# One signal for each exponential, and one wait for each transpose, in the attention steps of a gated block

## The edit

Each exponential increments `probs_ready`, so the semaphore counts heads and not groups. Each transpose waits for the count of its own head. The reciprocal waits for 16 counts a step instead of 4. The order of the work on every engine stays, as do all buffers.

```diff
                 for v in range(HQ):
                     h = q * HQ + v
                     ins = act.activation(probs[:, q, v, :], bank[q][:, v * P:(v + 1) * P], ACT.Exp,
                                          bias=negmax[:, b.par, h:h + 1], accum_out=rsum[:, b.par, h:h + 1])
-                ins.then_inc(probs_ready, 1)
+                    ins.then_inc(probs_ready, 1)
...
             def reciprocal(b):
 
-                dve.wait_ge(probs_ready, b.n * 4 + 4)
+                dve.wait_ge(probs_ready, b.n * H + H)
...
             def transpose_probs(b, q):
-                pe.wait_ge(probs_ready, b.n * 4 + (q + 1))
                 for v in range(HQ):
+                    pe.wait_ge(probs_ready, b.n * H + q * HQ + v + 1)
                     ins = pe.transpose(bank[4 + q % 2][:, v * P:(v + 1) * P], probs[:, q, v, :], ident)
                 ins.then_inc(probs_transposed, 1)
```

## The program it belongs to

```python
qh = _split_heads(q @ wq_w.T + wq_b)        # q is layernorm(x), k and v are ctx
kh = _split_heads(k @ wk_w.T + wk_b)
vh = _split_heads(v @ wv_w.T + wv_b)
logits = jnp.einsum('bhqd,bhkd->bhqk', qh, kh) / np.sqrt(DEPTH) + mask
attn = jax.nn.softmax(logits, axis=-1)
out = jnp.einsum('bhqk,bhkd->bhqd', attn, vh)
...
x = x + jnp.tanh(g_xattn[0]) * (out @ dense_w.T + dense_b)
x = x + jnp.tanh(g_ffn[0]) * moe(layernorm(x))
```

## Where the time went without the edit

| | |
|---|---|
| time, median of 3 runs | 484.23 us (484.14 to 485.39) |
| the profiled execution's own time | 488.7 us |
| its span in the trace | 486.8 us |
| TensorE matmuls (PE) busy | 462.1 us, 95% of the span |
| TensorE weight loads (PEld) busy | 371.3 us, 76% |
| VectorE (DVE) busy | 351.3 us, 72% |
| ScalarE (ACT) busy | 314.2 us, 65% |
| GpSimd (POOL) busy | 304.5 us, 63% |
| granted TensorE clock, mean | 0.986 of full speed |
| chain that ended last, by engine | PE 80%, ACT 6%, issue 4%, DVE 4%, DMA 3% |
| transposes of the probabilities (L1555) in that chain | 11% |
| exponentials (L851) in that chain | 5% |

### One profiled run, no edit

How to read it: one execution, slowest core, us unless ns; L and a number is a source line. 1 busy time by engine, 2 the same in 40 slices (tenths; PEclk the granted TensorE clock), 3 DMA queues, 4 the chain that set the end, 5 groups by cost and what they waited for, 6 DMA issues and landing times.

```text
span 486.8 us, 16417 instructions
## 1 busy us (share of the span) xinstructions
PE 462.1 (95%) x4775; PEld 371.3 (76%) x4775; DVE 351.3 (72%) x1128; ACT 314.2 (65%) x1481; POOL 304.5 (63%) x668
## 2 busy tenths in 40 slices
PE   8999999999999999999999998888799999999991
PEld 4888888888888888888888886776689998555540
DVE  3678999898898898998998987664345544555640
ACT  2589899889899898898898897341223322244340
POOL 5475577686776776777777676574556565445321
PEclk9899999999999999999999999998999999999997
DMA  7263566312212212212111272389778888899700
GB/s 238 78 217 134 145 179 158 54 40 47 51 37 45 52 33 52 46 32 65 34 44 36 68 213 73 92 234 290 227 222 265 259 253 247 299 300 280 243 9 7
DMA packets 38765, 65.68 MB, mean 135 GB/s; under 512 B 12457, under 2 KB 27055, under 8 KB 38704
## 3 DMA queue, kind: packets, MB, share of 16 engines
q1 hardware_dynamic: 26272, 35.33, 26.4%
q10 hardware_dynamic: 7424, 19.60, 12.6%
q0 software_dynamic: 5008, 10.01, 7.2%
HBM read 55.84 MB, written 9.99 MB: 135 GB/s over the span
## 4 chain that ended last, share of the span: by engine, by line
PE 80%; ACT 6%; issue 4%; DVE 4%; DMA 3%; POOL 1%; POOLq 0%; ACTq 0%; DVEq 0%
PE bank L1555 11%; PE bank L1624 10%; PE bank L1475 9%; PE bank L1466 8%; PE bank L1614 6%; ACT arena L851 5%; PE bank L1547 5%; PE bank L1508 5%; PE bank L1563 5%; PE bank L1692 5%; PE bank L1489 5%; PE bank L1610 2%; PE bank L1453 2%; PE bank L1542 2%; DMA g_rows<-token_rows,fetch_idx 2%
## 5 line engine op out<-in xcount | busy, mean ns | idle before, releaser
L851 ACT ACTIVATE arena<-bank,negmax 128x128 f32<-128x128 f32 x512 | 179.6, 403 | 13.0 <-DVE negmax L1129 13.0
L851 ACT ACTIVATION_READ_ACCUMULATOR arena<-bank,negmax 128x1 f32 x512 | 124.2, 243 | 0.0
L1129 DVE TENSOR_REDUCE negmax<-bank 128x4 f32<-128x512 f32 x128 | 84.5, 682 | 9.9 <-PE bank L1547 8.9
L1555 PE MATMUL bank<-C,arena 128*128 128x128 f32 x512 | 78.9, 277 | 1.7 <-ACT arena L851 1.2
L604 POOL DMA_INDIRECT out<-g_out,g_name x39 | 39.2, 1006 | 64.9 <-DVE g_name L1084 47.4
L809 ACT ACTIVATE hid_t<-bank,w_ring 128x128 f32<-128x128 f32 x100 | 28.5, 369 | 72.6 <-PE bank L1466 52.3
L1624 PE MATMUL bank<-arena 128*128 128x128 f32 x512 | 71.6, 283 | 0.4 <-ACT arena L877 0.2
L1555 PEld LDWEIGHTS bank<-C,arena 128*128 128x128 f32 x512 | 60.5, 141 | 12.2 <-ACT arena L851 2.4
L1624 PEld LDWEIGHTS bank<-arena 128*128 128x128 f32 x512 | 62.7, 193 | 8.0 <-issue 7.0
L1095 DVE SCALAR_TENSOR_TENSOR g_out<-bank,g_name,g_out 128x256 f32<-128x256 f32 x39 | 18.8, 483 | 59.8 <-PE bank L1475 24.6
L859 ACT ACTIVATE arena<-bank 128x512 f32<-128x512 f32 x64 | 40.8, 638 | 24.6 <-PE bank L1555 24.3
(11 more groups left out here) (179 smaller groups left out, 997.9 us busy)
## 6 DMA issues: line engine op xcount, KB each, us to landing
w_ring<-w1b ACTq DMA_DIRECT2D x15, 642.0 KB
w_ring<-w1b ACTq DMA_DIRECT2D x14, 514.0 KB
W<-w SPq DMA_DIRECT2D x14, 512.0 KB
arena<-w1b SPq DMA_DIRECT2D x14, 512.0 KB, 4.1
w_ring<-w1b SPq DMA_DIRECT2D x10, 642.0 KB
token_rows<-rows SPq DMA_DIRECT2D x32, 129.0 KB
arena<-x SPq DMA_DIRECT2D x32, 128.0 KB
arena<-ctxt SPq DMA_DIRECT2D x31, 128.0 KB, 3.8
```

The costliest lines, as they stand in the source:

```text
L851: ins = act.activation(probs[:, q, v, :], bank[q][:, v * P:(v + 1) * P], ACT.Exp, bias=negmax[:, b.par, h:h + 1], accum_out=rsum[:, b.par, ...
L1129: dve.tensor_reduce(negmax[:, b.par, q * HQ:(q + 1) * HQ], bank[q][:, :].rearrange("p (v k) -> p v k", v=HQ), axis=AX_X, op=ALU.max, negat ...
L1555: ins = pe.transpose(bank[4 + q % 2][:, v * P:(v + 1) * P], probs[:, q, v, :], ident)
```

## Forecast, written ahead of the run

The prediction took TensorE to bound the attention steps, with the softmax loop nearly as tight. From 484.2 us it took 2.0 us regained waiting and added 0.2 us for extra waits: 482.4 us, between 480.0 and 485.6 us.

## On the chip

Run time went down by 0.75%.

| | before | after |
|---|---|---|
| time, median of 14 runs each | 485.06 us (483.71 to 487.07) | 481.28 us (480.26 to 483.38) |
| ratio, 95% interval | | 0.9925 (0.9909 to 0.9941) |
| span of the profiled execution | 486.8 us | 480.3 us |
| from the second step's score products to the last step's (30 steps) | 24.39 to 294.24: 269.85 us | 22.68 to 289.15: 266.47 us |

What follows compares the result with a forecast made beforehand.

Steps and rivals of the forecast that it cites:

- TensorE bounds the steps, the chain runs almost wholly over its matmuls, and the first group alone is late: 32 attention steps, 9.0 us each in the stretch read: TensorE's matmuls bound them; only each step's first transpose group gains.
- Up to 0.19 us a step is at stake, 0.11 us on average by the 3.6 us of waits: First transpose group: 0.63 against 0.44 us with ready data; TensorE's 3.6 us of waits for exponentials spread over 32 steps.
- VectorE has only 0.07 us to spare in one kind of step, so about half comes back: VectorE between statistics (end 160.09) and next maxima (160.16): 0.07 us free, other parity has more; some 2 us regained.
- The softmax loop takes about as long as TensorE's: Maxima on VectorE, sixteen exponentials on ScalarE, reciprocal on VectorE: about as long as TensorE's chain, so two engines nearly tight.
- 384 further waits cost TensorE 0.2 us: TensorE's queue: 12 more waits a step, mostly hidden at one per 0.11 us transpose; 0.2 us taken off the gain.
- The way to the other side: Each extra TensorE wait delays the weight load behind it, 0.02 us net: 7.7 us, total 489.9; slower by over 0.3%: 0.19.
- The signals of the exponentials cost nothing: ScalarE: 384 more signals should be free, since exponentials keep their pace across group borders, where one already signals.

## Review

### Why the prediction was right in direction and range, and short in size

The prediction was 482.4 us, between 480.0 and 485.6, from 484.2: a gain of 1.8 us. Measured were 481.28 us against 485.06 us for the kernel before in the same set of runs, a gain of 3.8 us, twice as much.

The main cause of the measured gain: ahead of the first group of transposes in a step, TensorE waited for the end of the fourth exponential while the first three heads lay ready. With the finer wait in this group alone the kernel took 481.78 us (ratio 0.9935), with finer waits in the other three groups alone 484.98 us (1.001), and with only the fourth transpose of the first group on a wait of its own 481.35 us (0.9906). The chain shows it as the first group's time: 0.63 us in the stretch read before, 0.44 us after.

Point by point:

- **TensorE bounds the steps, the chain runs almost wholly over its matmuls, and the first group alone is late.** Right for the group, as the three runs just named show. The chain was misread: in the stretch read it ran from 160.16 to 171.69 us over the maxima, the exponentials and VectorE, so the softmax loop set the pace there once in an iteration.
- **Up to 0.19 us a step is at stake, 0.11 us on average by the 3.6 us of waits.** Right in size. The 30 steps from the second to the last became shorter by 3.38 us, 0.113 us each. That the waits fit so well is partly luck: the trace lists only twelve of them, of matmuls and weight loads together, while the chain shows the first group late in nearly every step, by 0.19 and 0.10 us in turn in the program's loop and by 0.11 and 0.02 us in its unrolled part. The steps became shorter by 0.14 us each in the loop and by 0.09 us outside it.
- **VectorE has only 0.07 us to spare in one kind of step, so about half comes back.** This is the step that failed, and it is the term that was mis-sized: 2.0 us, where the steps gave 3.4. In the loop, 16 of the 30 steps, the 0.07 us undersized the room. It ran from the recorded end of the statistics to the start of the maxima, and VectorE can start the maxima before that end: the distance from the start of the last statistics instruction, 0.18 us long, to the start of the maxima was 0.25 us before and 0.10 us after, so 0.15 us had been free. With 0.03 us less from the start of the maxima to the first exponential (0.80 before, 0.77 after), one turn of the softmax loop went from 9.00 to 8.81 us, as far as the first group had been late. The other kind of step had no more room there: by the same reading 0.08 us. In the unrolled steps the 0.07 us is no limit for another reason: maxima that start late are made up for in the next step, in which VectorE waited 0.32 to 0.36 us for the scores in the kernel before and 0.25 to 0.31 us after.
- **The softmax loop takes about as long as TensorE's.** Right, and after the change it is at its limit in the loop. Without two small matmuls, 0.35 us less of TensorE's work in each step, the 16 steps of the loop became shorter by 0.02 us each, and the maxima started 0.5 us after the end of the scores; over all 30 steps it was 0.11 us each.
- **384 further waits cost TensorE 0.2 us.** No cost was seen. With three of the four groups waiting head by head and the first not, the kernel took 1.001 (0.9991 to 1.003) of the time before, and its 30 steps 269.49 against 269.85 us. With every wait written twice, a ready group of four transposes still took 0.44 us. The way to the other side that the prediction named, 0.02 us for each wait, had no row behind its price and is thereby excluded: the doubling alone would have cost 10 us, and the median rose by 1.2 us, the 30 steps by 0.5 us. The Trainium skill, "TensorE: Matmul & The Clock Gate", section "Architectural detail: the array is 16× 32×32, not 1× 128×128", gives TensorE a queue of 64 instructions; the trace agrees as far as a wait met behind queued transposes didn't show, and no run here measures the depth.
- **The signals of the exponentials cost nothing.** Right. With the signals alone the kernel took 0.9992 (0.9974 to 1.0011) of the time before, and an exponential still started every 0.34 to 0.36 us. The Trainium skill, "VectorE: DVE Perf Modes", section "The DRAIN you can't avoid", says of VectorE that a semaphore after each of eight copies costs nothing extra; here ScalarE behaves the same way.

The rest of the gain in the medians, 3.8 against 3.4 us in the steps, is within their scatter of some 3 us from lowest to highest run.

What is left of the late first group stands in three steps only, the first ones of the loop's second, third and fourth iteration. In the step whose group began at 168.17 us and took 0.60 us, the scores ended at 165.71 us and VectorE started the maxima at 166.08, 0.37 us later; in the step at 159.34 us it was 0.17 us and the group was in time. This was read from the trace and not tried.

### What to carry to other kernels

Where a consumer reads a tile piece by piece and waits for the last piece, look at the row of its first piece: if it is longer than the same rows with ready data (here 0.63 against 0.44 us), the difference is what a finer wait can give, and one extra wait ahead of the last piece was enough here. Fulfilled waits and extra signals were free here between the transposes; with every wait doubled, TensorE idled 0.9 us in all at three starts of iterations.
When a second loop looks tight, measure its room before capping a gain by it. Compare the distance between the starts of two instructions with the distance that they keep where nothing holds them (here 0.25 against 0.10 us), as a recorded end can lie behind the next start. And add up the idle time over a whole period of the pattern, two steps in the unrolled part here. Once the first loop is relieved, the next cut of the same engine's work may bring little: 0.35 us of TensorE's work gave 0.11 us a step on average, and 0.02 us where the second loop had no room left.

### What the runs showed of the hardware

- A step in the unrolled part of the kernel before took 8.92 us and one in its loop 9.00 us, with the same instructions otherwise. The handover from the maxima to the first exponential was 0.04 us in the unrolled part (79.10 + 0.69 = 79.79, start at 79.83) and 0.11 us in the loop (151.16 + 0.69 = 151.85, start at 151.96). In the loop the counts that the waits name depend on the iteration; whether that is the reason was not tested. After the change this difference no longer reached TensorE: its steps took 8.80 to 8.81 and 8.90 us in turn in both parts, but for the steps at the starts of loop iterations.
- Two fulfilled waits for each 0.11 us transpose did not lengthen a group of four (0.44 us), yet with them the start of a loop iteration left TensorE idle for 0.37 us, which with one wait each it did not.
- On VectorE the maxima started 0.10 us after the start of a statistics instruction with a recorded duration of 0.18 us, where nothing held them: a recorded end isn't the moment from which the next instruction can start.
- The two kinds of steps took 8.92 us each in the unrolled part before and 8.81 and 8.90 us after: in the steps with the 0.1 us of rank matmuls TensorE had filled the wait with work, so the change gained only 0.02 us there.
